# An eight-core attention, SwiGLU and expert kernel: the second query pair moved ahead, a context task from copied rows, and edits at layer norm 3, the router and the bias rows

## The chip, the cores and the metric

One Trainium2 chip; the program runs on its 8 cores, each on 256 of the 2048 rows of x, with no traffic between the cores. The metric is the device time of the slowest core in microseconds.

## What is computed

Two transformer layers on x (4 x 512 x 512, float32), with a context of 4 x 512 x 256:

```
x = x + tanh(g_xattn[0]) * mix0(layernorm(x), ctx)      # softmax attention of ctx with itself, applied to x's columns
x = x + tanh(g_ffn[0])   * swiglu(layernorm(x))         # 512 -> 2 x 2048 -> 512
x = x + tanh(g_xattn[1]) * xattn1(layernorm(x), ctx)    # 16 heads of 128, rmsnorm on q and k, softmax, Wo
x = x + tanh(g_ffn[1])   * moe(layernorm(x))            # 8 experts, top 2 of a router, plus a shared expert
```

xattn1 for a head: q = rmsnorm(h Wq), k = rmsnorm(ctx Wk), v = ctx Wv, softmax(q k^T / sqrt(128)) v, and the heads' outputs times Wo. The router: logits = h gate_w, the two largest of 8 through a softmax are the weights of their experts; each expert adds its bias row b2.

## The kernel before

Every core does its 256 rows (two tiles t = 0, 1 of 128 rows) against all 512 context rows. All products are in float32 parts: a value is split into a high part (written as fp32r by ScalarE) and a low part (the difference, by VectorE or GpSimd), and a product is three matmuls, high x high, high x low and low x high (`three`, L138 to L140). Weights come in 68 tiles of 128 x 1024 through three raw slots (SP's DMA queue, L537) into a ring of four converted tiles: ScalarE makes W_hi (L282), GpSimd (POOL) or VectorE (DVE) W_lo (L287). `tile_after(x)` converts the tile that takes the place of x in the ring; `FIRST_RELEASES` and `SECOND_RELEASES` say in which head, and at which of two places in it, ScalarE does so in the attention.

The order of each engine is written out by hand, in one block for each engine, with semaphores between them. It runs: attention of layer 0, SwiGLU in 8 groups with the projections of the keys (K, KT) of layer 1 filled in between, then `GAP_FILL`, eight context tasks that project the values V (four row blocks each for the last two quarters of the heads) and that fill PE's waits around layer norm 2 and the start of the attention of layer 1, then 16 heads, then layer norm 3, the first expert, the router, and nine more expert groups.

A head h goes through these steps: PE makes its scores (L138 to L140 with `KT`, two row tiles of 512 columns each, waits for the split query `q_lo`); DVE takes the maximum (`maximum`, L974) and multiplies it by the query's scale into a bias (L980, waits for `rq`); ScalarE takes the exponential (L730); DVE divides by the sum (`normalise`, L991, writes XN); PE transposes (`probs_t`, L1258); ScalarE copies the high half (L765), DVE makes the low half (`probs_lo`, L996); PE multiplies with the values (`heads_out`), ScalarE and DVE split the head's output (`head_hi` L736, `head_lo` L1002, in KT), and PE multiplies it with Wo (`out_product`). Queries are made for two heads at a time, a pair: `queries(p, t)` (12 matmuls of 256 columns), ScalarE's copy and square (L713, L720), DVE's sum (L964), POOL's power -0.5 (L573, `rq`), `queries_t` (four transposes, L1237), and the split (L726, L969). From the third pair on the two halves are made three heads and two heads ahead. The second pair is made within head 0: its first half ahead of `probs_t(0)`, its second behind `scores(1)`.

At layer norm 3 the residual (L892), the statistics (L309, L311) and the scaling are on DVE, the sum with epsilon (L315) and the power -0.5 (L317) on POOL, the scaling of row tile 0 on ScalarE (L328). Eight `keep_warm` products of the identity (L1123) are issued between the last output product and the first expert.

The router (L138 to L140 with XTh or XTl and an 8-column stationary KT) is 2 tiles x 4 chunks x 3 = 24 matmuls; its weights and the bias rows B2 are converted in head 8 (L793, L794 on ScalarE, L1034, L1036 on DVE).

```
                for h in range(H):
...
                    probs_t(h)
                    if h + 1 < H:
                        scores(h + 1)
                    if h + QUERY_LEAD < H:
                        queries((h + QUERY_LEAD) // 2, (h + 1) % 2)
                    for product in OUT_FIRST.get(h, []):
                        out_product(*product)
                    if h == 0:
                        heads_out(0)
                    if h % 2 == 0 and h + 2 < H:
                        queries_t(h // 2 + 1)
                    if h:
                        heads_out(h)
```

Behind the loop come the products of `OUT_LAST`: (12, 1), (15, 0), (14, 1), (15, 1), as (head, row tile).

## Time and profile before

| what | us |
|---|---|
| median of three runs | 326.58 |
| the three runs | 325.04, 326.58, 356.86 |
| the profiled execution, its own time | 325.62 |
| span of its slowest core, first to last instruction | 323.9 |
| spans of its eight cores | 322.6 to 323.9 |
| TensorE (PE) busy | 313.5 |
| VectorE (DVE) busy | 228.5 |
| ScalarE (ACT) busy | 217.8 |
| GpSimd (POOL) busy | 149.7 |
| granted TensorE clock of the slowest core | 0.999 |

All rows below are of the slowest core (7). Times in a timeline are microseconds from the span's start: when an instruction starts, how long it takes, engine, line, operation, what it writes and reads, shapes, and in brackets the idle time of that engine ahead of it with what released it. PE's matmuls are pipelined and their ends are modelled, so two successive ones overlap as drawn.

### The profile page before, as it was taken

To read this page: it belongs to the slowest core of one execution; us is meant where nothing else is said; L and a number is where in the kernel's file an instruction comes from. 1 tells how busy PE (TensorE), PEld (TensorE's weight loads), DVE (VectorE), ACT (ScalarE), POOL (GpSimd) and SP (SyncE) were. 2 spreads that over 40 slices of the span, in tenths; PEclk is the share of its full clock that TensorE was granted. 3 is DMA by queue.
4 is the path that set the end of the run, shared out by engine and by line. 5 is a ranking of instruction groups with operands and counts; after the bars stand their busy time and mean duration, and the time that the engine had idled before them with its cause. 6 is when DMAs were issued, how large, how long until landed. Compare 5 with 4: busy or idle time off the path is not lost.

```text
span 323.9 us, 5472 instructions; the slowest of 8 cores (322.6 to 323.9 us)
## 1 busy us (share of the span) xinstructions
PE 313.5 (97%) x2005; PEld 279.4 (86%) x2005; DVE 228.5 (71%) x406; ACT 217.8 (67%) x374; POOL 149.7 (46%) x110
## 2 busy tenths in 40 slices
PE   6899999999999999999999999999999989999996
PEld 5787899989989989888779999998988879899995
DVE  3697668655653654959688888898998556966754
ACT  3596776675676675668768687787776666856541
POOL 2426783295298395470634362543315443253410
PEclk9999999999999999999999999999999999999999
DMA  4923327736527636160230412203200523575701
GB/s 99 267 76 111 131 68 194 211 117 191 179 85 194 164 103 198 66 177 20 68 130 2 130 67 66 100 33 130 67 0 6 161 95 98 168 238 165 238 8 65
DMA packets 11312, 37.92 MB, mean 117 GB/s; under 512 B 1531, under 2 KB 1787, under 8 KB 11286
## 3 DMA queue, kind: packets, MB, share of 16 engines
q1 hardware_dynamic: 11142, 37.32, 37.8%
q8 instruction: 16, 0.26, 0.4%
q10 hardware_dynamic: 144, 0.26, 0.2%
q14 instruction: 10, 0.08, 0.1%
HBM read 37.05 MB, written 0.52 MB: 116 GB/s over the span
## 4 chain that ended last, share of the span: by engine, by line
PE 81%; DVE 6%; ACT 4%; DMA 3%; issue 2%; POOL 2%; SPq 0%; ACTq 0%
PE PS L138 20%; PE PS L139 19%; PE PS L140 19%; PE PS L370 12%; PE PS L1258 4%; PE PS L416 2%; DVE XN L991 2%; PE PS L1177 2%; DMA RAW<-ctx_t 2%; DMA RAW<-wkv 1%; POOL W_lo L287 1%; ACT W_hi L282 1%; ACT PS L730 1%; DVE NMAX L974 1%; PE PS L1237 1%
## 5 line engine op out<-in xcount | busy, mean ns | idle before, releaser
L287 POOL TENSOR_TENSOR W_lo<-RAW,W_hi 128x1024 fp32r<-128x1024 f32 x38 | 92.4, 2437 | 84.8 <-ACT W_hi L282 83.4
L282 ACT ACTIVATE W_hi<-RAW 128x1024 fp32r<-128x1024 f32 x68 | 71.4, 1056 | 15.4 <-PE PS L140 7.8
L138 PE MATMUL PS<-XTh,W_hi 128*128 128x256 f32 x200 | 56.9, 285 | 0.1
L140 PE MATMUL PS<-XTh,W_lo 128*128 128x256 f32 x200 | 56.6, 283 | 0.0
L139 PE MATMUL PS<-XTl,W_hi 128*128 128x256 f32 x200 | 56.6, 283 | 0.0
L287 DVE TENSOR_TENSOR W_lo<-RAW,W_hi 128x1024 fp32r<-128x1024 f32 x30 | 40.2, 1346 | 15.9 <-ACT W_hi L282 15.4
L138 PEld LDWEIGHTS PS<-XTh,W_hi 128*128 128x128 f32 x200 | 38.3, 192 | 1.1 <-DVE XTl L355 0.5
L139 PEld LDWEIGHTS PS<-XTl,W_hi 128*128 128x128 f32 x200 | 38.3, 192 | 0.6
L140 PEld LDWEIGHTS PS<-XTh,W_lo 128*128 128x128 f32 x200 | 38.3, 192 | 0.0
L370 PE MATMUL PS<-W_hi,CTX_OR_PROBS 128*128 128x512 f32 x128 | 34.9, 396 | 0.0
L730 ACT ACTIVATE PS<-PS,NB,RQ 128x512 f32<-128x512 f32 x32 | 24.0, 749 | 12.6 <-DVE NB L980 12.6
L468 POOL TENSOR_TENSOR RK<-SSK,NHALF 128x4 f32<-128x4 f32 x16 | 20.2, 1263 | 24.0 <-DVE SSK L453 24.0
L138 PE MATMUL PS<-W_hi,KT 128*128 128x512 f32 (+1 forms) x74 | 29.0, 392 | 0.3 <-DVE KT L1002 0.3
L139 PE MATMUL PS<-W_lo,KT 128*128 128x512 f32 (+1 forms) x74 | 28.7, 387 | 0.0
L140 PE MATMUL PS<-W_hi,KT 128*128 128x512 f32 (+1 forms) x74 | 28.4, 384 | 0.0
L370 PEld LDWEIGHTS PS<-W_hi,CTX_OR_PROBS 128*128 128x128 f32 x128 | 23.0, 189 | 4.4 <-DVE KT L457 0.3
L991 DVE TENSOR_SCALAR XN<-PS,RSUM 128x512 f32<-128x512 f32 x32 | 24.0, 751 | 1.1
L996 DVE TENSOR_TENSOR CTX_OR_PROBS<-PS,CTX_OR_PROBS 128x512 fp32r<-128x512 f32 x32 | 21.8, 685 | 3.9 <-ACT CTX_OR_PROBS L765 3.8
L573 POOL TENSOR_TENSOR RQ<-VQ,NHALF 128x4 f32<-128x4 f32 x8 | 8.1, 1011 | 35.3 <-DVE VQ L964 35.3
L974 DVE TENSOR_REDUCE NMAX<-PS 128x1 f32<-128x512 f32 x32 | 21.8, 682 | 0.5 <-PE PS L140 0.5
L471 POOL TENSOR_TENSOR WORK<-WORK,RK 128x512 f32<-128x512 f32 x16 | 19.7, 1233 | 1.3
L370 PE MATMUL PS<-W_lo,CTX_OR_PROBS 128*128 128x512 f32 x64 | 19.8, 392 | 0.4 <-POOL W_lo L287 0.4
(170 smaller groups left out, 750.5 us busy)
## 6 DMA issues: line engine op xcount, KB each, us to landing
RAW<-wb SPq DMA_DIRECT2D x24, 512.0 KB, 4.0
RAW<-wd SPq DMA_DIRECT2D x20, 512.0 KB, 3.8
RAW<-wc SPq DMA_DIRECT2D x16, 512.0 KB, 3.8
RAW<-wkv SPq DMA_DIRECT2D x8, 512.0 KB, 4.9
X<-x SPq DMA_DIRECT2D x2, 256.0 KB, 6.0
RAW<-wa SPq DMA_DIRECT2D x1, 256.0 KB, 3.6
RAW<-ctx_t ACTq DMA_DIRECT2D x1, 256.0 KB, 4.0
RAW<-ctx_t SPq DMA_DIRECT2D x1, 256.0 KB, 5.4
```

Of the source, the lines that this page charges most:

```text
L138: nc.tensor.matmul(out, a_hi, b_hi, start=first, stop=False)
L139: nc.tensor.matmul(out, a_hi, b_lo, start=False, stop=False)
L140: return nc.tensor.matmul(out, a_lo, b_hi, start=False, stop=last)
L282: nc.scalar.activation(W_hi[:, i % RING, :], RAW[:, slot, :], ACT.Copy).then_inc(w_hi, 1)
L287: ops.tensor_tensor(W_lo[:, i % RING, :], RAW[:, raw_of(i)[0], :], f32(W_hi[:, i % RING, :]), ALU.subtract).then_inc(w_lo[LO_ON_VECTOR[i]], 1)
L370: last = nc.tensor.matmul(PS[:, KV_BANK[kv_at(task)], :], x[:, c, rows], w[:, c * 512:(c + 1) * 512], start=c == 0 and k == 0, stop=c == C ...
L468: nc.gpsimd.tensor_tensor(RK[:, t, :], SSK[:, t, :], NHALF[:, 0:4], ALU.pow).then_inc(k_rms, 1)
L471: nc.gpsimd.tensor_tensor(k, k, RK[:, t, :].unsqueeze(2).to_broadcast([P, 4, HD]), ALU.mult).then_inc(k_norm, 1)
L730: nc.scalar.activation(PS[:, S_BANK + t, :], PS[:, S_BANK + t, :], ACT.Exp, bias=NB[:, t:t + 1], scale=RQ[:, h // 2 % 2, h % 2, t:t + 1], ...
L974: nc.vector.tensor_reduce(NMAX[:, t:t + 1], PS[:, S_BANK + t, :], AX_X, ALU.max, negate=True).then_inc(c_max, 1)
L991: nc.vector.tensor_scalar(P32[:, t, :], PS[:, S_BANK + t, :], RSUM[:, t:t + 1], None, ALU.mult).then_inc(c_nrm, 1)
L996: nc.vector.tensor_tensor(CP[:, 1, half], PS[:, T_BANK + j, :], f32(CP[:, 0, half]), ALU.subtract).then_inc(c_t_lo, 1)
```

## The change

Seven edits, in the order of the program:

- POOL copies the last 128 context rows (high and low part) into LAST_ROWS ahead of layer norm 2, and the last value task, `GAP_FILL[7]`, reads them from there. LAST_ROWS lies in the memory that B2_RAW takes later; so B2_RAW is cleared after that task, and the transfers of the bias rows go behind the weight tile ("Wo", 2) in SP's queue rather than behind ("Wq", 0).
- Both halves of the second query pair are made right behind the scores of head 0, the second half in the bank that the head outputs use; the pair's transposes and then `GAP_FILL[7]` follow the scores of head 1. ScalarE, DVE and POOL get the matching order; DVE makes the second low half of head 0 behind the maxima of head 1, as in all other heads.
- In head 14 the conversion that follows ("Wq", 7) moves from the first to the second place.
- An output product waits for the low part of the head only ahead of its third matmul.
- At layer norm 3 DVE adds epsilon.
- The router's weights are stacked: 16 stationary columns (high and low part), 16 matmuls, two transposes of 16 rows, and a sum of the two halves (L1084 in the new file) in place of the copy L1063.
- The bias rows are converted among the experts: on ScalarE in group 2, on DVE in group 3.

```diff
-FIRST_RELEASES[14] = [("Wo", 4), ("Wq", 7)]
+FIRST_RELEASES[14], SECOND_RELEASES[14] = [("Wo", 4)], [("Wq", 7)]
...
+        with nc.sbuf_tensor("LAST_ROWS", [P, 2, CC, P], F32R) as LAST_ROWS:
+            pass
         B2_RAW = sb("B2_RAW", [B2_ROWS, D])
...
         def ln_rsqrt(pool, k, t):
-            pool.wait_ge(ln_mv, T * k + t + 1)
-            nc.gpsimd.tensor_scalar(VE[:, t:t + 1], MV[:, t, 1:2], EPS, None, ALU.add).then_inc(ln_ve, 1)
+            if k < 3:
+                pool.wait_ge(ln_mv, T * k + t + 1)
+                nc.gpsimd.tensor_scalar(VE[:, t:t + 1], MV[:, t, 1:2], EPS, None, ALU.add).then_inc(ln_ve, 1)
             pool.wait_ge(ln_ve, T * k + t + 1)
...
+                    stationary = LAST_ROWS[:, k % 2, c, :] if task == GAP_FILL[7] else x[:, c, rows]
+                    last = nc.tensor.matmul(PS[:, KV_BANK[kv_at(task)], :], stationary, w[:, c * 512:(c + 1) * 512],
...
+            if task == GAP_FILL[7]:
+                pe.wait_ge(last_rows, 1)
...
+        GW = KT[:, 4096:4096 + DC * 2 * E].rearrange("p (c e) -> p c e", c=DC)
+        GWh, GWl = GW[:, :, 0:E], GW[:, :, E:2 * E]
...
+        def query_bank(p, t):
+            return O_BANK if (p, t) == (1, 1) else Q_BANK
...
@@ SP's block @@
+                    if tile == ("Wo", 2):
                         sp.wait_ge(b2_zero, 1)
                         for k in range(3):
                             sp.dma_start(B2_RAW[32 * k:32 * k + E + 1, :], b2_in).then_inc(gate_ld, 16)
...
@@ POOL's block @@
                         if which[0] == ("d", SWIGLU_GROUPS - 2):
+                            nc.gpsimd.tensor_copy(LAST_ROWS[:, :, :, :], CP.rearrange("p k (c n) -> p k c n", c=CC)[:, :, :, 3 * P:S]).then_inc(
+                                last_rows, 1)
...
                 tile_after(("Wq", 0))
+                pool.wait_ge(kv_mm, kv_at(GAP_FILL[7]) + 1)
+                nc.gpsimd.memset(B2_RAW[:, :], 0.0).then_inc(b2_zero, 1)
+                query_rms(1)
                 tile_after(("V", 3))
...
@@ ScalarE's block @@
-                kv_scalar(act, GAP_FILL[7])
                 copy_queries(1, 0)
                 square_queries(1, 0)
+                copy_queries(1, 1)
...
                     if h == 0:
-                        copy_queries(1, 1)
+                        split_queries(1)
                         square_queries(1, 1)
+                        kv_scalar(act, GAP_FILL[7])
...
-                        nc.scalar.activation(B2, B2_RAW[:, :], ACT.Copy).then_inc(b2_hi, 1)
...
+                    if g == 2:
+                        nc.scalar.activation(B2, B2_RAW[:, :], ACT.Copy).then_inc(b2_hi, 1)
...
@@ DVE's block @@
-                kv_vector(dve, GAP_FILL[7])
                 query_sums(1, 0)
                 for h in range(H):
                     if h:
                         head_lo(h - 1)
+                    if h == 1:
+                        kv_vector(dve, GAP_FILL[7])
                     probs_lo(h, 0)
-                    if h == 0:
-                        probs_lo(0, 1)
...
+                    probs_lo(h, 1)
                     if h + 1 < H:
                         normalise(h + 1)
+                    if h == 0:
+                        queries_lo(1)
...
                     ln_stats(dve, 3, t)
+                    dve.wait_ge(ln_mv, T * 3 + t + 1)
+                    nc.vector.tensor_scalar(VE[:, t:t + 1], MV[:, t, 1:2], EPS, None, ALU.add).then_inc(ln_ve, 1)
...
+                    if g == 3:
+                        dve.wait_ge(b2_hi, 1)
+                        nc.vector.tensor_tensor(B2[B2_LO], B2_RAW[B2_LO, :], f32(B2[B2_LO]), ALU.subtract).then_inc(b2_lo, 1)
...
@@ PE's block @@
-                    pe.wait_ge(o_lo, h + 1)
+                    pe.wait_ge(o_hi, h + 1)
...
-                    three(nc, PS[:, t, :], hi[:, rows], lo[:, rows], wh[:, w], wl[:, w], h == 0, h == H - 1).then_inc(wo_mm, 1)
+                    nc.tensor.matmul(PS[:, t, :], hi[:, rows], wh[:, w], start=h == 0, stop=False)
+                    nc.tensor.matmul(PS[:, t, :], hi[:, rows], wl[:, w], start=False, stop=False)
+                    pe.wait_ge(o_lo, h + 1)
+                    nc.tensor.matmul(PS[:, t, :], lo[:, rows], wh[:, w], start=False, stop=h == H - 1).then_inc(wo_mm, 1)
...
                 scores(0)
-                kv_tensor(pe, GAP_FILL[7])
                 queries(1, 0)
+                queries(1, 1)
...
-                    if h + QUERY_LEAD < H:
+                    if h and h + QUERY_LEAD < H:
                         queries((h + QUERY_LEAD) // 2, (h + 1) % 2)
...
                     if h == 0:
+                        queries_t(1)
+                        kv_tensor(pe, GAP_FILL[7])
                         heads_out(0)
-                    if h % 2 == 0 and h + 2 < H:
+                    if h and h % 2 == 0 and h + 2 < H:
                         queries_t(h // 2 + 1)
...
                     for c in range(DC):
-                        last = three(nc, PS[0:E, GT_BANK, rows], GWh[:, c, :], GWl[:, c, :], XTh[:, c, rows], XTl[:, c, rows],
-                                     c == 0, c == DC - 1)
+                        for x in (XTh, XTl):
+                            last = nc.tensor.matmul(PS[0:2 * E, GT_BANK, rows], GW[:, c, :], x[:, c, rows],
+                                                    start=c == 0 and x is XTh, stop=c == DC - 1 and x is XTl)
```

DVE from the evacuation behind the normalisation of head 0 to the normalisation of head 1 (V is a value task, VQ the query sums, CTX_OR_PROBS the low halves, NMAX and NB maximum and bias, XN the normalised probabilities). Before:

```order
108 L462 TENSOR_TENSOR V<-PS,V 128x512 x2
109 L964 TENSOR_REDUCE VQ<-SQ_Q 128x2
110 L996 TENSOR_TENSOR CTX_OR_PROBS<-PS,CTX_OR_PROBS 128x512 x2
111 L974 TENSOR_REDUCE NMAX<-PS 128x1
112 L980 TENSOR_SCALAR NB<-NMAX,RQ 128x1
113 L974 TENSOR_REDUCE NMAX<-PS 128x1
114 L980 TENSOR_SCALAR NB<-NMAX,RQ 128x1
115 L987 RECIPROCAL RSUM<-SUMS 128x1
116 L991 TENSOR_SCALAR XN<-PS,RSUM 128x512
```

DVE in the same place of the changed kernel, from the evacuation on to the moved one in head 1 (HIDDEN_OR_QUERIES is the split query, KT the head's output):

```order
108 L469 TENSOR_TENSOR V<-PS,V 128x512
109 L984 TENSOR_REDUCE VQ<-SQ_Q 128x2
110 L1016 TENSOR_TENSOR CTX_OR_PROBS<-PS,CTX_OR_PROBS 128x512
111 L994 TENSOR_REDUCE NMAX<-PS 128x1
...
115 L1016 TENSOR_TENSOR CTX_OR_PROBS<-PS,CTX_OR_PROBS 128x512
...
119 L1011 TENSOR_SCALAR XN<-PS,RSUM 128x512
120 L989 TENSOR_TENSOR HIDDEN_OR_QUERIES<-PS,HIDDEN_OR_QUERIES 128x512
121 L984 TENSOR_REDUCE VQ<-SQ_Q 128x2
122 L1022 TENSOR_TENSOR KT<-PS,KT 128x256
123 L469 TENSOR_TENSOR V<-PS,V 128x512
```

One evacuation and one low half no longer stand ahead of the maxima of head 1; the half comes behind them, the evacuation behind the first head's output.

POOL from the conversions ahead of the first query scale (RQ) to the third scale. Before:

```order
72 L287 TENSOR_TENSOR W_lo<-RAW,W_hi 128x1024 x3
73 L573 TENSOR_TENSOR RQ<-VQ,NHALF 128x4
74 L287 TENSOR_TENSOR W_lo<-RAW,W_hi 128x1024 x2
75 L573 TENSOR_TENSOR RQ<-VQ,NHALF 128x4
76 L287 TENSOR_TENSOR W_lo<-RAW,W_hi 128x1024
77 L573 TENSOR_TENSOR RQ<-VQ,NHALF 128x4
```

POOL in the same place of the changed kernel (B_RAW are the raw bias rows):

```order
72 L290 TENSOR_TENSOR W_lo<-RAW,W_hi 128x1024 x3
73 L586 TENSOR_TENSOR RQ<-VQ,NHALF 128x4
74 L290 TENSOR_TENSOR W_lo<-RAW,W_hi 128x1024
75 L623 MEMSET B_RAW 73x512
76 L586 TENSOR_TENSOR RQ<-VQ,NHALF 128x4
77 L290 TENSOR_TENSOR W_lo<-RAW,W_hi 128x1024 x2
78 L586 TENSOR_TENSOR RQ<-VQ,NHALF 128x4
```

The scale of the second pair has gone ahead of one conversion, and the clearing of the bias rows stands ahead of it.

## Rows read from the trace of the kernel before

**Rows 1.** The page: busy us (share of the span) and instructions of PE.

```profile
PE 313.5 (97%) x2005; PEld 279.4 (86%) x2005; DVE 228.5 (71%) x406; ACT 217.8 (67%) x374; POOL 149.7 (46%) x110
```

**Rows 2.** Busy time by stage: length, PE, PEld, DVE, ACT, POOL, clock, DMA.

```profile
167.00:210.00 43.00, 43.00 (x296) 39.52 (x295) 36.54 (x82) 32.24 (x67) 17.44 (x9) 1.00 0.21 68
...
257.00:263.00 6.00, 4.74 (x35) 3.96 (x34) 4.62 (x12) 3.03 (x6) 1.83 (x5) 1.00 0.29 87
263.00:322.00 59.00, 58.21 (x392) 52.99 (x390) 39.39 (x59) 33.65 (x52) 20.56 (x8) 1.00 0.45 139
```

**Rows 3.** PE's timeline, the five waits of heads 0 to 2.

```profile
150.75 0.98 PE L1258 MATMUL PS<-IDENT,XN 128*128 128x128 f32 x7 [0.18 <-DVE XN L991]
...
156.34 0.66 PE L1237 MATMUL PS<-IDENT,SQ 128*128 128x128 f32 x4 [0.35 <-ACT SQ L713]
...
158.41 0.50 PE L138 MATMUL PS<-KT,HIDDEN_OR_QUERIES 128*128 128x512 f32 x1 [0.37 <-DVE HIDDEN_OR_QUERIES L969]
...
163.85 0.38 PE L138 MATMUL PS<-CTX_OR_PROBS,V 128*128 128x256 f32 x1 [0.26 <-DVE CTX_OR_PROBS L996]
...
165.56 0.98 PE L1258 MATMUL PS<-IDENT,XN 128*128 128x128 f32 x7 [0.46 <-DVE XN L991]
```

**Rows 4.** DVE's timeline from 150 to 166 us, heads 0 to 2.

```profile
150.61 1.28 DVE L462 TENSOR_TENSOR V<-PS,V 128x512 fp32r<-128x512 f32 x2
...
152.13 1.28 DVE L996 TENSOR_TENSOR CTX_OR_PROBS<-PS,CTX_OR_PROBS 128x512 fp32r<-128x512 f32 x2
153.33 0.68 DVE L974 TENSOR_REDUCE NMAX<-PS 128x1 f32<-128x512 f32 x1
...
156.25 0.75 DVE L991 TENSOR_SCALAR XN<-PS,RSUM 128x512 f32<-128x512 f32 x1
...
162.14 0.21 DVE L980 TENSOR_SCALAR NB<-NMAX,RQ 128x1 f32<-128x1 f32 x1 [1.48 <-issue]
...
164.76 0.75 DVE L991 TENSOR_SCALAR XN<-PS,RSUM 128x512 f32<-128x512 f32 x1
```

**Rows 5.** POOL's timeline around layer norm 2 and in head 1.

```profile
132.36 0.22 POOL L315 TENSOR_SCALAR VE<-MV 128x1 f32<-128x1 f32 x1 [4.14 <-DVE MV L311]
...
158.65 2.42 POOL L287 TENSOR_TENSOR W_lo<-RAW,W_hi 128x1024 fp32r<-128x1024 f32 x1 [2.81 <-ACT W_hi L282]
```

**Rows 6.** Timelines of ACT, DVE and PE, heads 8 to 10.

```profile
212.13 0.62 ACT L794 ACTIVATE KT<-B_RAW 73x512 fp32r<-73x512 f32 x1
...
213.32 0.68 DVE L1036 TENSOR_TENSOR KT<-B_RAW,KT 9x512 fp32r<-9x512 f32 x1
...
219.12 0.98 PE L1258 MATMUL PS<-IDENT,XN 128*128 128x128 f32 x7 [0.29 <-DVE XN L991]
```

**Rows 7.** Timelines of ACT, PE and DVE, heads 14 and 15.

```profile
245.80 2.01 ACT L282 ACTIVATE W_hi<-RAW 128x1024 fp32r<-128x1024 f32 x2
...
250.47 0.98 PE L1258 MATMUL PS<-IDENT,XN 128*128 128x128 f32 x7 [0.17 <-DVE XN L991]
...
254.74 0.42 DVE L1002 TENSOR_TENSOR KT<-PS,KT 128x256 fp32r<-128x256 f32 x1 [1.77 <-ACT KT L736]
...
255.31 0.47 PE L138 MATMUL PS<-W_hi,KT 128*128 128x512 f32 x1 [0.33 <-DVE KT L1002]
255.61 0.39 PE L139 MATMUL PS<-W_lo,KT 128*128 128x512 f32 x1
```

**Rows 8.** PE's timeline at the router, first and last of 24 matmuls.

```profile
265.03 0.22 PE L138 MATMUL PS<-XTh,KT 128*8 128x128 f32 x1
...
266.41 0.22 PE L140 MATMUL PS<-XTh,KT 128*8 128x128 f32 x1
```

**Rows 9.** Timelines of DVE, POOL and PE at layer norm 3.

```profile
257.89 0.72 DVE L892 SCALAR_TENSOR_TENSOR X<-PS,TG,X 128x512 f32<-128x512 f32 x1
...
258.07 0.22 POOL L315 TENSOR_SCALAR VE<-MV 128x1 f32<-128x1 f32 x1 [1.32 <-DVE MV L311]
...
262.08 0.36 PE L1347 MATMUL PS<-XTh,W_hi 128*128 128x256 f32 x1 [0.24 <-ACT XTh L396]
```

More of the change, by code:

```diff
@@ L369, in kv_products @@
                 for c in range(CC):
-                    last = nc.tensor.matmul(PS[:, KV_BANK[kv_at(task)], :], x[:, c, rows], w[:, c * 512:(c + 1) * 512],
+                    stationary = LAST_ROWS[:, k % 2, c, :] if task == GAP_FILL[7] else x[:, c, rows]
+                    last = nc.tensor.matmul(PS[:, KV_BANK[kv_at(task)], :], stationary, w[:, c * 512:(c + 1) * 512],
                                             start=c == 0 and k == 0, stop=c == CC - 1 and k == 2)
@@ L512, in build @@
         GS = SQ[:, 50:66].rearrange("p (t e) -> p t e", t=T)
[L513 removed]
+        LGT = SQ[0:2 * E, 128:128 + N]
         LMAX, GSUM = SQ[:, 66:68], SQ[:, 68:70]
@@ L1227, in queries @@
                         w = slice(c * 2 * HD, (c + 1) * 2 * HD)
-                        last = three(nc, PS[:, Q_BANK, t * 2 * HD:(t + 1) * 2 * HD], XTh[:, c, rows], XTl[:, c, rows], wh[:, w],
+                        last = three(nc, PS[:, bank, t * 2 * HD:(t + 1) * 2 * HD], XTh[:, c, rows], XTl[:, c, rows], wh[:, w],
                                      wl[:, w], c == 0, c == DC - 1)
```

32 lines of the change are left out of this document (15 added, 17 removed).

## The prediction

> **What bounds the kernel now.** I read the page's busy line first: TensorE (PE) is busy 313.5 of 323.9 us [rows 1]. Modelled matmul ends overlap the next start, so that share proves little by itself. The table by stages [rows 2] says more. From 167 to 210 us PE is busy 43.00 of 43.00, and there every head has its usual waits, all satisfied in time; the clock is granted in full (1.00) in each stage. From 257 to 263, around the last layer norm, PE is busy 4.74 of 6.00. VectorE (DVE) is the second engine of the attention with 36.54 of 43.00. So this kernel is bound by PE's instruction stream, and a change pays only by removing PE instructions or closing one of PE's few waits.
>
> I then went through PE's timeline for idle time in brackets. Five waits stand between 150 and 166 us, in heads 0 to 2 [rows 3]: 0.18, 0.35, 0.37, 0.26 and 0.46. Because a matmul is drawn 0.16 us longer than its pitch (transposes: 0.27 long, one every 0.11), each costs about 0.16 more than its bracket: 1.62 + 5 x 0.16 = 2.42 us. Then come one wait in head 10 [rows 6], one at head 15 and one at the last output products [rows 7]. These are what the change can reach; the stretches between them hold nothing to win.
>
> **Heads 0 to 2.** Second query pair: no matmul is added or dropped, only moved. Before, the pair's first half ran ahead of the transposes of head 0 and the second behind the scores of head 1; the copy of the second half, the transposes and the split then stood in one line, and PE waited for each link: 156.34 for the copy, 158.41 for the split [rows 3]. Now both halves run right after the scores of head 0, in two banks, and the last context value task (six matmuls of 512 columns) fills in behind the scores of head 1. The wait at 150.75 stays: it is for the normalised probabilities of head 0, and as much work stands ahead of it as before.
>
> DVE [rows 4]: at 150.61 it evacuates two value tasks in 1.28 us, at 152.13 it makes both low probability halves in 1.28, and only at 153.33 comes the maximum of head 1. Now one evacuation (0.64) and one half (0.64) leave that place; the maximum could start at 153.33 - 1.28 = 152.05, but its scores, three matmuls behind the seven transposes of 150.75 (0.75 long, so from 151.5 on), are done about 152.4, so it starts near 152.55, 0.78 earlier. The half comes back behind the second maximum (0.64, less what the exponentials leave open), so the second normalisation starts about 0.37 earlier: it ends 156.63 rather than 156.25 + 0.75 = 157.00. PE's seven transposes behind it start about 156.68 instead of 157.05, and end 0.75 later at 157.45. The split query needs ScalarE's half, made meanwhile, and one DVE subtraction of 512 columns (0.64) after 156.63, so it lands about 157.3, in time. Scores of head 2 thus start at 157.45 instead of 158.41: 0.96 gained.
>
> Then the larger link. At 162.14 DVE waits 1.48 us for the query scale [rows 4]: POOL computes it behind a low-weight subtraction of 2.42 that began at 158.65 and ended at 161.07 [rows 5], in the remaining 1.0 us. Now the scale stands ahead of that subtraction and needs only the vector sums, by estimate at 157.6 (the split's end and one short reduction), so it is ready by 158.7. What takes the wait's place is DVE itself: the moved evacuation (0.64) now stands ahead of the low half of head 1. After the sums DVE waits for ScalarE's copy of head 0, by estimate until 158.0 to 158.3, then makes that copy's low part (0.4), evacuates (0.64) and makes a low half (0.64): it reaches the first maximum of head 2 at about 159.6 to 159.9, and the bias is ready near 160.4 to 160.9 rather than 162.14 + 0.21 = 162.35. The second normalisation keeps its distance to that bias, less what the two exponentials no longer wait for; it ended 164.76 + 0.75 = 165.51, and ends between 163.65 and 164.05. PE's transposes of head 2 then start at 163.7 to 164.1 instead of 165.56: 1.5 to 1.9 gained. From there the engines stand to one another as before. I take **1.6**; bounds 0 (DVE gives it all back) and 2.42 (every wait gone).
>
> Covers: the copy of the last context rows on POOL (128x512) is not in this trace; POOL's subtraction of twice the columns takes 2.42, and POOL is idle 4.14 us ahead of 132.36 in the place where it is put [rows 5], so between 0 and 2.4 of it is hidden: cost 0. Without that cover it would delay the third layer norm, by up to 2.4. Clearing the bias rows moves into a stretch in which POOL waits for the vector sums, ahead of the scale (queued behind it: the scale, then the subtraction): 0. The three bias transfers go behind a later weight load on SP's queue, the one that waits for the subtraction of 158.65; queued behind them is only a load that waits for the next subtraction, and their first use was at 212.13 [rows 6]: 0.
>
> **Head 8.** The bias copy on ScalarE (0.62 at 212.13) and its subtraction on DVE (0.68 at 213.32) go [rows 6]. DVE's next operations then wait for ScalarE's copies of the head and of the probabilities, so by estimate 0.4 of the 0.68 arrives at head 10's second normalisation. PE waits 0.29 + 0.16 = 0.45 there, at 219.12. I take **0.4**, bounds 0 and 0.45. The same two operations come back among the experts, where DVE is busy 39.39 and ScalarE 33.65 of 59.00 us [rows 2]: 0; without cover they cost 0.62 + 0.68.
>
> **Head 14.** Two weight conversions in a row (2.01 us at 245.80) hold up the exponentials of head 15; with one of the two put behind them they start up to 1.0 earlier, but DVE still has the low half of head 14 ahead of the normalisation, so by estimate 0.2 arrives. PE's wait at 250.47 is 0.17 + 0.16 [rows 7]: **0.2**, bounds 0 and 0.33.
>
> **Last output products.** PE waits at 255.31, 0.33 + 0.16, for DVE's low half of head 15, 0.42 from 254.74, itself released by ScalarE's high half just before [rows 7]. Now two of three matmuls need the high half alone; at a pitch of 0.39 - 0.16 = 0.23 they fill 0.46 of the 0.49. All that follows, the layer norm too, hangs on this product: **0.45**, bounds 0 and 0.49.
>
> All 32 output products get one more wait. If a wait in mid-group, though satisfied, kept the next weights (128 columns, 0.11 in [rows 3]) from loading ahead, that would be 32 x 0.11 = 3.5; but 43.00 of 43.00 [rows 2] holds dozens of such waits. I take 0.
>
> **Layer norm 3.** Adding epsilon moves from POOL (0.22 at 258.07) to DVE, where a 128x1 operation takes 0.21 [rows 9, 4]. For row tile 0 that saves one hand-over, about 0.05. But DVE's residual of row tile 1, which began at 257.89, now stands behind the addition and its wait: about 258.15, 0.26 later, and so does tile 1's scale, 0.22 later net. PE's first expert matmul at 262.08 needs tile 0 and the first half of tile 1; about 0.1 of the delay has slack. I book a **loss of 0.1** (from a gain of 0.05 to a loss of 0.3).
>
> **Router.** 24 matmuls from 265.03 to 266.41 start every 0.06 us [rows 8]; 16 remain, with 16 stationary columns rather than 8: 8 x 0.06 = **0.48**. The nearest row for a wider load is the transposes' 128 columns at 0.11 [rows 3], so the bounds are a gain of 0.48 and a loss of 16 x 0.11 - 24 x 0.06 = 0.32; I take the first, since 16 columns are near to 8 and the stream of 128 columns is unchanged. The Trainium skill ("TensorE: Matmul & The Clock Gate", section "LDWEIGHTS (loading the stationary operand)") lets the load grow with the columns, by P / 1.2 ns: an estimate of 6.7 ns more for each of 16, 0.11 in all if none is hidden, and the saving would be 0.37. DVE's sum in place of a copy is as short and PE does not wait for it.
>
> **Sum.** 1.6 + 0.4 + 0.2 + 0.45 - 0.1 + 0.48 = 3.03. The profiled execution took 325.62 us (its span 323.9 and 1.7 around it, untouched): 325.62 - 3.03 = 322.6. The median of the runs shown, 326.58, lies 0.96 above that execution, the lowest, 325.04, 0.58 below.
>
> **Rivals.**
> (A) The loop of maximum, exponential and normalisation is the limit in heads 0 to 2 and the waits come back one link later; the moved evacuation lengthens that loop. For it: DVE is nearly full there. Against it: the 1.48 wait for the scale is no DVE work. Gain 1.43 without the first term: 324.2.
> (B) Every wait named closes and the layer norm costs nothing: 2.42 + 0.45 + 0.33 + 0.49 + 0.48 = 4.2: 321.4. Against it: the wait at 150.75 has no reason to go.
> (C) Slower. PE stands still between the keep-warm products and the first expert, now about 0.1 longer; if the clock fell to 1.2 GHz there, the first expert and the router, from 262.08 to one pitch past 266.41 [rows 9, 8], would take twice their 4.4 us: 325.62 - 3.03 + 4.4 = 327.0. It decides as soon as more than 3.0 us of PE work runs at the lower level. Against it: 257 to 263 shows 1.00 with 1.26 us not busy [rows 2]. The eight keep-warm products and the order of that stretch are unchanged.
> (D) The waits in mid-group cost their 3.5 us: 325.62 - 3.03 + 3.5 = 326.1. Against it: the row named above.
>
> **Chances.** Forecast 0.62, A 0.20, B 0.10, C 0.04, D 0.04. The range 320.9 to 325.2 takes in A and B with 0.3% for the spread of runs and leaves out C and D. A measurement of this kernel can tell about 2% from no change; 2% is 6.5 us, more than all waits and instructions named: faster 0.02, within 2% 0.96, slower 0.02.
>
> **What would show it.** In the new profile: the second transposes of head 2 about 1.6 us earlier than 165.56, DVE's wait for the scale gone, no wait at the query transposes; PE's wait near 219 under 0.1; the last output products without a wait; 16 router matmuls 0.06 apart; the first expert 0.1 later after the residual than before. Wrong would be: a new wait of DVE's or PE's over 0.5 in heads 1 to 3, router matmuls 0.09 apart, a clock under 1.00 after 255, or POOL's copy pushing the third layer norm.

## The result, and the profile after

Six executions each: 321.84 us (median; 321.36 to 323.12) after the change, 325.24 before (the profiled execution, 325.62, counted in place of one of 356.86). The ratio is 0.9895, with a 95% interval of 0.9873 to 0.9916. Such executions, in which several cores show a granted clock of 0.98 or less (where the cores are on record) and take far longer, are left out here and below. So the change makes the kernel about 1% faster: 3.4 us, where 3.03 were forecast, and 322.6 was forecast for the time.

The profiled execution after the change (its own time 323.12, span 321.4 on core 4, the slowest) has a longer start than the one before: core 4's first score product of head 0 starts at 146.99, the median of the cores at 145.36 (before 145.47; core 7, from which the rows ahead of the prediction are, at 146.01). Its times below are therefore 0.98 later than the same work in [rows 3 to 9] where nothing was gained. Because of such starts, the span of a single execution says little about a change of 3 us. What can be compared is the distance between two instructions on one core. The table has such distances, from the starts of these instructions in the trace: the first score product of head 0, the last of the eight transposes of a head's probabilities, the first keep-warm product behind the output products, the first transposes of layer norm 3, the first expert product, the first router product, the product behind the router, the last matmul. Each is the median of the eight cores; except where a clock is spoken of below, the cores differ by 0.05 us at most in a stretch and by 0.1 in the whole.

| stretch | before | after | gained | forecast |
|---|---|---|---|---|
| first score product to transposes of head 0 | 5.45 | 5.45 | 0 | 0 |
| to head 1 | 6.31 | 5.97 | 0.34 | |
| to head 2 | 8.51 | 6.76 | 1.75 | 1.6 with the line above |
| to head 9 (seven heads) | 47.23 | 47.23 | 0 | 0 |
| to head 10 | 6.32 | 5.97 | 0.35 | 0.4 |
| to head 14 (four heads) | 25.09 | 25.10 | -0.01 | 0 |
| to head 15 | 6.22 | 5.97 | 0.25 | 0.2 |
| to the end of the output products | 6.27 | 5.81 | 0.46 | 0.45 |
| to the first transposes of layer norm 3 | 2.75 | 2.60 | 0.15 | |
| to the first expert product | 1.87 | 2.11 | -0.24 | -0.1 with the line above |
| to the router | 2.95 | 2.94 | 0 | 0 |
| router | 1.44 | 0.95 | 0.49 | 0.48 |
| to the last matmul | 54.46 | 54.46 | 0 | 0 |
| all | 174.87 | 171.32 | 3.55 | 3.03 |

The page after the change, PE's line and the chain by engine. The answer to [rows 1]: eight matmuls fewer, PE's busy time as before, in a span that is shorter.

```profile
PE 313.5 (98%) x1997; PEld 280.4 (87%) x1997; DVE 228.8 (71%) x408; ACT 217.1 (68%) x374; POOL 150.2 (47%) x109
...
PE 91%; DVE 4%; ACT 2%; DMA 2%; issue 1%; POOL 0%; DVEq 0%
```

Busy time by stage after the change, core 4, columns as in [rows 2]. The middle heads are as full as before; from 255 to 261, around layer norm 3, PE has still 1.35 us to spare.

```profile
150.00:167.00 17.00, 16.63 (x110) 14.61 (x109) 15.54 (x35) 13.82 (x29) 8.62 (x5) 1.00 0.31 92
167.00:210.00 43.00, 43.00 (x296) 39.46 (x295) 36.35 (x81) 33.10 (x69) 17.43 (x9) 1.00 0.23 76
...
255.00:261.00 6.00, 4.65 (x35) 3.89 (x34) 5.07 (x13) 3.39 (x6) 1.39 (x3) 1.00 0.27 87
```

PE's timeline after the change in heads 0 to 3, what is left of the five waits of [rows 3]. The query transposes (153.93) follow on the scores without a wait, the scores of head 2 (158.43) follow on the transposes of the probabilities, and what PE waits for now is the second half of a head's probabilities (157.69; that of head 2 comes 0.18 late, too little for a bracket).

```profile
153.93 0.60 PE L1264 MATMUL PS<-IDENT,SQ 128*128 128x128 f32 x4
154.29 1.18 PE L375 MATMUL PS<-W_hi,LAST_ROWS 128*128 128x512 f32 x4
...
157.69 0.98 PE L1285 MATMUL PS<-IDENT,XN 128*128 128x128 f32 x7 [0.23 <-DVE XN L1011]
158.43 0.47 PE L138 MATMUL PS<-KT,HIDDEN_OR_QUERIES 128*128 128x512 f32 x1
```

DVE's timeline after the change, head 1 to head 2, the answer to [rows 4]. The wait of 1.48 for the scale is gone; from 157.56 on DVE has 0.21 us without work until the second maximum is made.

```profile
157.56 0.68 DVE L989 TENSOR_TENSOR HIDDEN_OR_QUERIES<-PS,HIDDEN_OR_QUERIES 128x512 fp32r<-128x512 f32 x1
158.15 0.41 DVE L984 TENSOR_REDUCE VQ<-SQ_Q 128x2 f32<-128x258 f32 x1
158.77 0.42 DVE L1022 TENSOR_TENSOR KT<-PS,KT 128x256 fp32r<-128x256 f32 x1 [0.21 <-ACT KT L754]
159.11 0.68 DVE L469 TENSOR_TENSOR V<-PS,V 128x512 fp32r<-128x512 f32 x1
159.71 0.68 DVE L1016 TENSOR_TENSOR CTX_OR_PROBS<-PS,CTX_OR_PROBS 128x512 fp32r<-128x512 f32 x1
160.31 0.68 DVE L994 TENSOR_REDUCE NMAX<-PS 128x1 f32<-128x512 f32 x1
161.02 0.21 DVE L1000 TENSOR_SCALAR NB<-NMAX,RQ 128x1 f32<-128x1 f32 x1
...
163.65 0.75 DVE L1011 TENSOR_SCALAR XN<-PS,RSUM 128x512 f32<-128x512 f32 x1
```

POOL's timeline after the change, the answer to [rows 5]: the copy of the last context rows takes 0.61 and POOL then still waits 3.58 us for layer norm 2; the scale is made at 158.64, ahead of the subtractions.

```profile
129.16 0.61 POOL L611 CAST LAST_ROWS<-CTX_OR_PROBS 128x512 fp32r<-128x512 f32 x1
133.35 0.22 POOL L319 TENSOR_SCALAR VE<-MV 128x1 f32<-128x1 f32 x1 [3.58 <-DVE MV L314]
...
156.77 0.53 POOL L623 MEMSET B_RAW<- 73x512 f32 x1
158.64 1.02 POOL L586 TENSOR_TENSOR RQ<-VQ,NHALF 128x4 f32<-128x4 f32 x1 [1.35 <-DVE VQ L984]
159.63 4.76 POOL L290 TENSOR_TENSOR W_lo<-RAW,W_hi 128x1024 fp32r<-128x1024 f32 x2
```

PE's timeline after the change around layer norm 3 and at the router, the answers to [rows 9] and [rows 8]: 16 router products from 262.90 on, 0.06 apart, as the 24 were. New is the wait of 0.23 at 258.95, for DVE's scaling of row tile 1.

```profile
257.84 0.66 PE L343 MATMUL PS<-IDENT,XN 128*128 128x128 f32 x4 [0.88 <-ACT XN L332]
258.33 0.39 PE L1147 MATMUL PS<-IDENT 128*128 128x128 f32 x2
258.95 0.76 PE L389 MATMUL PS<-IDENT,XN 128*128 128x128 f32 x4 [0.23 <-DVE XN L383]
259.95 0.36 PE L1379 MATMUL PS<-XTh,W_hi 128*128 128x256 f32 x1 [0.24 <-ACT XTh L401]
...
262.90 0.22 PE L1421 MATMUL PS<-XTh,KT 128*16 128x128 f32 x1
262.96 0.22 PE L1421 MATMUL PS<-XTl,KT 128*16 128x128 f32 x1
...
263.79 0.22 PE L1421 MATMUL PS<-XTl,KT 128*16 128x128 f32 x1
```

### The profile page after: what moved, and what is told of

It reads as the page before. It is cut to its first block, busy times and chain, and to the rows that moved or that the text cites. A ratio compares the mean times of both kernels' runs of the same rounds, so it can differ in the third digit from the quotient of the medians.

```text
span 321.4 us, 5457 instructions; the slowest of 8 cores (318.7 to 321.4 us)
## 1 busy us (share of the span) xinstructions
PE 313.5 (98%) x1997; PEld 280.4 (87%) x1997; DVE 228.8 (71%) x408; ACT 217.1 (68%) x374; POOL 150.2 (47%) x109
## 4 chain that ended last, share of the span: by engine, by line
PE 91%; DVE 4%; ACT 2%; DMA 2%; issue 1%; POOL 0%; DVEq 0%
PE PS L138 19%; PE PS L140 19%; PE PS L139 19%; PE PS L375 12%; PE PS L1285 5%; PE PS L1311 2%; PE PS L423 2%; PE PS L1312 2%; PE PS L1314 2%; PE PS L1201 2%; DMA RAW<-ctx_t 2%; PE PS L1158 2%; DVE XN L1011 1%; PE PS L1167 1%; PE PS L1264 1%; DVE NMAX L994 1%
## 5 line engine op out<-in xcount | busy, mean ns | idle before, releaser
L375 PE MATMUL PS<-W_hi,CTX_OR_PROBS 128*128 128x512 f32 x124 | 33.8, 396 | 0.0
L375 PEld LDWEIGHTS PS<-W_hi,CTX_OR_PROBS 128*128 128x128 f32 x124 | 22.3, 189 | 4.2 <-DVE KT L464 0.3
L460 DVE TENSOR_REDUCE SSK<-SQ 128x4 f32<-128x516 f32 x16 | 11.0, 690 | 12.7 <-ACT SQ L447 12.7
L783 ACT ACTIVATE CTX_OR_PROBS<-PS 128x512 fp32r<-128x512 f32 x32 | 17.4, 598 | 2.8 <-PE PS L1285 2.2
L375 PE MATMUL PS<-W_lo,CTX_OR_PROBS 128*128 128x512 f32 x62 | 19.0, 390 | 0.0
L138 PE MATMUL PS<-CTX_OR_PROBS,V 128*128 128x256 f32 x64 | 18.6, 290 | 0.0
```

Of the source, the lines that this page charges most:

```text
L138: nc.tensor.matmul(out, a_hi, b_hi, start=first, stop=False)
L375: last = nc.tensor.matmul(PS[:, KV_BANK[kv_at(task)], :], stationary, w[:, c * 512:(c + 1) * 512], start=c == 0 and k == 0, stop=c == CC - ...
```

## Experiments

Twelve kernels, each one edit away from the kernel before or after (one has two). The theory: the gain is a sum of separate waits, each closed by its own edit. "Stretch" means a line of the table above.

### Heads 0 to 2: POOL's order or PE's

**scale_alone**, on the kernel before:

```
                 tile_after(("Wq", 0))
+                query_rms(1)
                 tile_after(("V", 3))
                 for h in range(H):
-                    if h % 2 and h + 1 < H:
+                    if h > 1 and h % 2 and h + 1 < H:
```

> The kernel before with one edit: POOL computes the scale of the second query pair ahead of the subtraction that it stood behind. PE's moved pair is not in it. Read from the last transposes of head 1 to those of head 2 (median of the cores): 8.51 us before, 6.76 after the whole change. Theory (two causes, each with its own waits): DVE's 1.48 us wait goes, and with it PE's waits at 163.85 and 165.56, 0.26 + 0.46 + 2 x 0.16 = 1.04, so 7.5 us there, head 1 unchanged at 6.31, and the time 325.2 - 1.0 = 324.2. Rival 1 (POOL's order is nearly all of it): 6.8 us there. Rival 2 (PE's moved pair is all of it, DVE's work fills the hole): 8.5 us there and no gain.

Measured: head 1 6.31, head 2 7.15 (1.36 gained); 324.0 us, ratio to before 0.996 (0.9928 to 0.9992).

**scale_late**, on the changed kernel:

```
-                query_rms(1)
                 tile_after(("V", 3))
+                query_rms(1)
```

> The changed kernel with one edit: POOL's scale of the second pair stands behind the subtraction again. Same stretch, 6.76 us after the change. Theory: the subtraction can begin when ScalarE's half is done (158.47 on core 4), takes 2.4, then the scale 1.0, so DVE's first bias of head 2 is at 161.8 rather than 161.02: 0.8 us later, and all of it arrives at PE, which already waits 0.18 there: 7.55 us, time 321.8 + 0.8 = 322.6; head 1 keeps its 5.97. Rival 1 (POOL's order is nearly all): 8.5 us. Rival 2 (PE's pair is all): 6.8 us.

Measured: head 1 5.96, head 2 7.76, 1.00 more than with the whole change; 323.26 us for 322.6 expected, ratio to before 0.9912 (0.9878 to 0.9946). DVE's wait is back, as is POOL's order; core 4, DVE and then POOL (an "issue" wait here is the one for the scale, which ends at 158.87 + 1.03):

```profile
158.27 0.68 DVE L994 TENSOR_REDUCE NMAX<-PS 128x1 f32<-128x512 f32 x1
159.99 0.21 DVE L1000 TENSOR_SCALAR NB<-NMAX,RQ 128x1 f32<-128x1 f32 x1 [1.04 <-issue]
```

```profile
156.50 2.41 POOL L290 TENSOR_TENSOR W_lo<-RAW,W_hi 128x1024 fp32r<-128x1024 f32 x1 [1.25 <-ACT W_hi L285]
158.87 1.03 POOL L586 TENSOR_TENSOR RQ<-VQ,NHALF 128x4 f32<-128x4 f32 x1
```

What follows: neither rival holds, though POOL's order is the larger part. It alone gives 1.36, PE's moved pair alone (with the orders of ScalarE and DVE that go with it) 0.34 + 0.75 = 1.09, both 2.09; they share 0.36, since either removes part of the same last wait. The pair alone does what it is for and then meets the scale. The theory's sizes were too small, 1.0 for 1.36 and 0.8 for 1.00. The reason of the first is in how the two waits were priced, from the timeline of PE in the kernel before (core 4):

```profile
162.15 0.28 PE L140 MATMUL PS<-CTX_OR_PROBS,V 128*128 128x256 f32 x1
162.69 0.39 PE L138 MATMUL PS<-CTX_OR_PROBS,V 128*128 128x256 f32 x1 [0.26 <-DVE CTX_OR_PROBS L996]
162.91 0.28 PE L139 MATMUL PS<-CTX_OR_PROBS,V 128*128 128x256 f32 x1
163.03 0.28 PE L140 MATMUL PS<-CTX_OR_PROBS,V 128*128 128x256 f32 x1
...
163.63 0.30 PE L1258 MATMUL PS<-IDENT,XN 128*128 128x128 f32 x1
164.40 0.98 PE L1258 MATMUL PS<-IDENT,XN 128*128 128x128 f32 x7 [0.47 <-DVE XN L991]
```

Products here start every 0.12. The wait puts 0.54 between two of them, 0.42 too much, which is the bracket and 0.16. But the next one comes 0.22 later, not 0.12: another 0.10. The bracket and 0.16 is the price of the late instruction alone. Counted so, from start to start, the second transposes of head 2 on this core hold 0.66 and 0.06 behind it, and the first transpose 0.13 with no bracket at all, as a stand (time in which PE starts nothing) under 0.16 is hidden by the length that is drawn. Together 0.42 + 0.10 + 0.13 + 0.66 + 0.06 = 1.37, against 1.36 measured.

**evac_later**, on the changed kernel: `kv_vector(dve, GAP_FILL[7])` goes from ahead of `probs_lo(1, 0)` to behind the two `maximum(2, t)`.

> The changed kernel with DVE's evacuation of the moved value task behind the maxima of head 2 rather than ahead of the low half of head 1. Theory (DVE is full from the split of the second pair to the second normalisation of head 2, so the order of its work there decides nothing): from the transposes of head 1 to those of head 2 6.76 us still, within 0.05. Rival (the evacuation holds up the loop of maximum, exponential and normalisation): the remaining wait of 0.18 goes, 6.6 us. Other rival (the product that needs the evacuated bank now waits): 6.9 us or more.

Measured: head 2 6.94. The second rival holds. The first output product of row tile 1 now waits for the bank that the evacuation frees; PE, core 0:

```profile
160.31 0.39 PE L1314 MATMUL PS<-W_hi,KT 128*128 128x512 f32 x1
160.89 0.47 PE L1311 MATMUL PS<-W_hi,KT 128*128 128x512 f32 x1 [0.18 <-DVE V L469]
```

That start is 0.34 late and the next one 0.07 more. In return the stand for the second half of the probabilities is gone, which in the changed kernel, from start to start on the same core, is 0.18 and 0.06 behind it: 0.41 - 0.24 = 0.17 of the 0.18 lost. Whether DVE's order decides anything by itself can't be read from this run, since PE came late for another reason.

### One undone at a time

**low_first**, on the changed kernel:

```
-                    pe.wait_ge(o_hi, h + 1)
+                    pe.wait_ge(o_lo, h + 1)
```

> The changed kernel with the output products waiting for the low half of the head ahead of their first matmul again. From the second transposes of head 15 to the end of the last output product: 6.27 us before, 5.81 after. Theory (the wait of 0.33 + 0.16 is what the two matmuls on the high half cover, nothing else): 6.27, and no other stretch changes by more than 0.03. Rival (the 32 waits in mid-group cost or give something in every head): heads 3 to 9, 47.23 us, change too, by up to 14 x 0.11 = 1.5.

Measured: 6.27; seven heads 47.25 and every other stretch within 0.02. So the covered wait is all of this term. Against the rival this run says nothing, since its products keep the wait ahead of their third matmul too. What does is the table: the kernel before has no such wait, the changed one has 14 in heads 3 to 9, and both take 47.23. Waits in mid-group that are met in time cost nothing.

**router_24**, on the changed kernel: the router as `three(...)` with `GWh` and `GWl` again, 8 rows of logits copied and transposed, no sum of two halves.

> The changed kernel with the router as 24 matmuls of 8 stationary columns again (the high and low rows stay interleaved in memory). From the first router product to the next expert's first: 1.44 us before, 0.95 after. Theory (the number of matmuls alone counts, each starts 0.06 behind the last, whatever the columns): 1.44. Rival (part of the 0.49 is the load of narrow columns out of two separate blocks, which is not brought back here): between 0.95 and 1.4.

Measured: 1.44; no other stretch changed, but for a core whose clock fell (see below). Between 8 and 16 columns the number of products alone counts.

**rows_head8**, on the changed kernel: the two lines for B2 go from expert groups 2 and 3 back to head 8.

> The changed kernel with the two conversions of the bias rows back in head 8, transfers left where the change puts them. From the second transposes of head 9 to those of head 10: 6.32 us before, 5.97 after; experts (from the end of the router to the last matmul) 54.46 in both. Theory: 6.32 again, the experts 54.46 still, since DVE and ScalarE have room there. Rival (part of the 0.35 came from heads that run earlier, or from the transfers moved off an earlier place): below 6.2.

Measured: to head 10 6.32, experts 54.45.

**both_first14**, on the changed kernel:

```
-FIRST_RELEASES[14], SECOND_RELEASES[14] = [("Wo", 4)], [("Wq", 7)]
+FIRST_RELEASES[14] = [("Wo", 4), ("Wq", 7)]
```

> The changed kernel with both weight conversions of head 14 ahead of the exponentials of head 15 again. From the second transposes of head 14 to those of head 15: 6.22 us before, 5.97 after. Theory: 6.22. Rival (the bias rows' or the products' edits made this gain): 5.97 to 6.1.

Measured: 6.22, all else as after the change. So four terms, 0.46, 0.49, 0.35 and 0.25, each come back whole with its own edit undone and move no other stretch.

### Layer norm 3, and TensorE's clock behind it

**ln3_split**, on the changed kernel:

```
-            if k < 3:
+            if k < 3 or t == 0:
                 pool.wait_ge(ln_mv, T * k + t + 1)
...
-                    dve.wait_ge(ln_mv, T * 3 + t + 1)
-                    nc.vector.tensor_scalar(VE[:, t:t + 1], ...
+                    if t:
+                        dve.wait_ge(ln_ve, T * 3 + t)
+                        dve.wait_ge(ln_mv, T * 3 + t + 1)
+                        nc.vector.tensor_scalar(VE[:, t:t + 1], ...
```

> The changed kernel with the addition of epsilon for row tile 0 of the last layer norm back on POOL, that of row tile 1 left on DVE. From the last output product to the first transposes 2.75 before, 2.60 after; from there to the first expert product 1.87 and 2.12; in all 4.62 and 4.72. Theory (DVE's addition for tile 0 saves tile 0 a hand-over but holds up the residual of tile 1, on which the first expert depends): first transposes back at 2.75, the first expert 0.25 earlier than after, 4.47 in all, time 0.25 below the changed kernel's. Rival (the first expert hangs on tile 0's chain, by way of ScalarE): 0.15 later, 4.87 in all.

Measured: 2.75 and 1.82, 4.57 in all; 321.48 us, ratio to before 0.9861 (0.983 to 0.9893). The theory has the sign: 0.14 below the changed kernel's 4.71, and 0.05 below the kernel before. The size is half of what was expected, since the rival's chain is close behind: PE now has both transposes early and waits, at 258.10, for ScalarE alone, which copies row tile 1 right behind row tile 0. PE, core 4:

```profile
256.28 0.66 PE L343 MATMUL PS<-IDENT,XN 128*128 128x128 f32 x4 [1.03 <-ACT XN L332]
256.77 0.39 PE L1149 MATMUL PS<-IDENT 128*128 128x128 f32 x2
257.10 0.76 PE L389 MATMUL PS<-IDENT,XN 128*128 128x128 f32 x4
258.10 0.36 PE L1381 MATMUL PS<-XTh,W_hi 128*128 128x256 f32 x1 [0.24 <-ACT XTh L401]
```

In four of the traces of these kernels (scale_late, evac_later, router_24, rows_head8) five cores in all needed 4.43 or 4.44 us from the first expert product to the router, where all other cores need 2.94 or 2.95. One of them is core 0 of rows_head8; here are its windows and those of core 1 of the same execution, which lie 1.0 later (columns as in [rows 2], the clock is the third number from the end):

```profile
core 0: us, PE busy (x) PEld busy (x) DVE busy (x) ACT busy (x) POOL busy (x), PEclk, DMA share, GB/s
255.30:257.90 2.60, 1.64 (x10) 1.09 (x10) 1.77 (x6) 1.55 (x3) 0.56 (x1) 1.00 0.22 90
257.90:260.02 2.12, 1.90 (x10) 1.93 (x11) 1.99 (x4) 1.34 (x3) 0.70 (x1) 0.62 0.00 0
260.02:262.00 1.98, 1.98 (x12) 1.98 (x12) 0.00 (x0) 0.00 (x0) 1.98 (x1) 0.55 0.58 159
262.00:264.50 2.50, 2.50 (x31) 2.48 (x30) 0.21 (x1) 1.66 (x5) 0.12 (x1) 1.00 0.61 221
...
core 1: us, PE busy (x) PEld busy (x) DVE busy (x) ACT busy (x) POOL busy (x), PEclk, DMA share, GB/s
...
258.90:261.02 2.12, 1.88 (x16) 1.89 (x16) 2.04 (x4) 1.40 (x3) 0.65 (x1) 1.00 0.00 0
```

And the first expert products of core 0, PE's timeline, with the wait ahead of the half transposes:

```profile
257.12 0.76 PE L389 MATMUL PS<-IDENT,XN 128*128 128x128 f32 x4 [0.23 <-DVE XN L383]
258.12 0.35 PE L1377 MATMUL PS<-XTh,W_hi 128*128 128x256 f32 x1 [0.24 <-ACT XTh L401]
...
258.43 0.41 PE L1377 MATMUL PS<-XTh,W_hi 128*128 128x256 f32 x1
258.64 0.41 PE L1378 MATMUL PS<-XTh,W_lo 128*128 128x256 f32 x1
```

The products start every 0.21 rather than 0.12, from the third on for 3.4 us: the clock is at the lower of its two levels (1.2 GHz; the granted clock is 0.55 of full speed from 260.02 to 262.00, the rise included). 16 products are 0.095 late each, 1.5 us. Ahead of it TensorE had stood still 1.06 us for the normalised row tile 0, then 0.40 us for row tile 1, then 0.41 for ScalarE's copy. (These stands are start to start, less the usual pitch.) In the kernel before the middle one is 0.15, in ln3_split 0.10. A core with such a stretch shows a mean clock of 0.995 in its record, which every execution has, traced or not. The Trainium skill ("TensorE: Matmul & The Clock Gate", section "A second HAM failure mode: psum-queue depth-cycling") tells of a kernel whose clock swings between its two levels because TensorE stands still shortly and often between groups of products; the two pitches here agree with it, and each fall here is a single one. Two runs asked for the cause:

**warm_three**, on the changed kernel, and **before_unwarmed**, on the kernel before (the second number is that of the keep-warm products between the first transposes and the half transposes):

```
-WARM_UP, KEEP_WARM = 9, (7, 1)
+WARM_UP, KEEP_WARM = 9, (7, 3)
```

```
-WARM_UP, KEEP_WARM = 9, (7, 1)
+WARM_UP, KEEP_WARM = 9, (7, 0)
```

> The changed kernel with two more keep-warm products between the first transposes of the last layer norm and the half transposes, where TensorE stands still for 0.40 us. What is asked: so far 13 of 144 records of a core in kernels with both additions of epsilon on DVE show a granted clock of 0.995 with a span some 1.5 us longer, and none of 160 in kernels with row tile 0's on POOL, where that stand is 0.10 to 0.15; in four of the five traced the clock is near half from the first expert product on, for 3.5 us. Theory (the longer stand ahead of the half transposes makes the clock fall there): the products fill the stand, none or at most one of the 48 or so records shows 0.995, the first expert starts as before this edit (2.11 behind the first transposes, at most 0.1 more), time 321.3 to 321.6. Rival (the falls have another cause, as chance or the shorter way from the heads): about 4 of 48 records, time as the changed kernel's, 321.8.

> The kernel before with one edit: no keep-warm product between the first transposes of the last layer norm and the half transposes, so that TensorE stands there some 0.2 longer, about as long as in the changed kernel (0.40). Theory (that stand is the cause): records of cores with a granted clock of 0.995 and 1.5 us more appear, some 4 of 48, though nothing else of the change is in; from the first transposes to the first expert 1.87 still. Rival (something else in the change is the cause): none of 48.

Records of a core at a clock of 0.995:

| kernels | the stand, us | records at 0.995 |
|---|---|---|
| before, scale_alone, ln3_split, ln_square | 0.10 to 0.15 | 1 of 328 |
| after, and its variants but those named | 0.40 | 14 of 152 |
| before_unwarmed | 0.37 | 21 of 88 |
| warm_three | none | 0 of 48 |

By executions, as several cores can fall in one, these are 1 of 41, 11 of 19, 9 of 11 and 0 of 6. Both theories hold: the falls go where the stand is filled, with nothing else changed (first expert product 2.11 behind the first transposes, as before that edit), and come, more often than expected, where a product is taken out of the kernel before, whose distances stay as they were (1.87, all 174.91). Of the before_unwarmed cores at 0.995 the two that were traced show 4.43 and 4.44 in that stretch. What the runs do not separate is this stand and the sum of the three, since both edits change both: the sum (median of the cores) is 1.70 us in ln3_split and 1.75 in before, 1.85 in after, 1.96 in before_unwarmed and 1.45 in warm_three, and the falls follow it as well, even from the second row to the third. The time of before_unwarmed is not told from that of before (ratio 1.0015, 0.9994 to 1.0037): a fall of 1.5 us counts only on a core that is not well ahead at the start. The time of warm_three missed what was expected (322.39 for 321.3 to 321.6; ratio 0.9886, 0.9862 to 0.9911): with no clock under 0.999 its slowest cores reached spans of 321.4, by their starts.

### What is left in the heads

**square_later**, on the changed kernel:

```
                         copy_queries((h + QUERY_LEAD) // 2, 1)
-                        square_queries((h + QUERY_LEAD) // 2, 1)
                     if h + 1 < H:
                         exps(h + 1, 1)
+                    if 0 < h < H - QUERY_LEAD and h % 2 == 0:
+                        square_queries((h + QUERY_LEAD) // 2, 1)
```

> The changed kernel with ScalarE's squares of the even heads put behind the second exponential of the next head (0.42 us of ScalarE work moved behind it). It reaches what the change left: heads 11 and 13 take 6.47 us each, 0.39 more than their work of 6.08, since the second half of the probabilities comes late. Theory: the second exponential starts 0.42 earlier, both gaps close, 6.1 us each, 0.7 to 0.8 gained in all, heads 3 to 9 unchanged at 47.23; time 321.8 - 0.75 = 321.1. Rival (the squares' sums or the scale come late in return, and the wait moves to the next head): no gain, or a loss of up to 0.4 for each.

Measured: heads 11 and 13 6.26 and 6.27 (0.2 gained each), heads 12 and 14 5.96 (0.12 each, not expected), heads 3 to 9 47.25; from the first score product to the last matmul 170.69, 0.63 less; 321.69 us for 321.1 expected, ratio to before 0.9868 (0.9829 to 0.9906). The rival falls. The 6.1 expected for heads 11 and 13 was wrong because these stretches hold the four query transposes of the head ahead of them, which the even ones don't. What went are stands without a bracket. From the first of the eight transposes of head 11 to the score product behind them it was 225.05 - 223.87 = 1.18 us in the changed kernel, and is 222.87 - 222.08 = 0.79 here; core 4, PE, the changed kernel and then this one:

```profile
223.87 1.24 PE L1285 MATMUL PS<-IDENT,XN 128*128 128x128 f32 x8
225.05 0.50 PE L138 MATMUL PS<-KT,HIDDEN_OR_QUERIES 128*128 128x512 f32 x1
```

```profile
222.08 1.04 PE L1286 MATMUL PS<-IDENT,XN 128*128 128x128 f32 x8
222.87 0.47 PE L138 MATMUL PS<-KT,HIDDEN_OR_QUERIES 128*128 128x512 f32 x1
```

**ln_square**: both edits, ln3_split and square_later.

> The changed kernel with the two edits that helped: epsilon of row tile 0 added on POOL, the squares of the even heads behind the second exponential. Theory (separate waits add up): from the first score product to the last matmul 171.32 us after the change, less 0.14 (measured with the first edit alone) and 0.65 (with the second): 170.53; time about 320.9, and no core at a clock of 0.995. Rival (the two overlap, or the shorter heads bring a new wait at the layer norm): 170.7 or more.

Measured: 170.56, as the sum (170.53), and no clock under 0.999. Ratio to before 0.9873 (0.9849 to 0.9897): faster than the kernel before. That it is faster than the changed kernel is shown by the distances (0.76 less on every core) and not by the times: the median is 322.21, for 320.9 expected. In the profiled execution the first score product starts at 147.28 on the slowest core, 5, and at 144.74 to 146.12 on the others.

## Why the prediction was right, and where it was not

- **The sum.** 3.55 for 3.03 by the distances, 3.40 by the medians. The forecast of 322.6 is 0.76 above the median: 0.38 because the profiled execution of before, against which the sum was made (325.62), lies that much above the median of before (325.24), 0.52 from the sum, and -0.14 that the distances don't account for (the starts scatter by more, see below).
- **Heads 0 to 2: mis-sized, 2.09 for 1.6.** This term carries nearly the whole error. Head 1 was right (0.34 for 0.37), so was the start of the scores of head 2: 158.43 - 0.98 = 157.45, as forecast. What failed is the step "After the sums DVE waits for ScalarE's copy of head 0, by estimate until 158.0 to 158.3": DVE goes on at 158.77 - 0.98 = 157.79, the three operations behind it take 1.54 us and not 1.68, so the first maximum of head 2 starts at 159.33 (for 159.6 to 159.9), and the second normalisation ends at 163.65 + 0.75 - 0.98 = 163.42 (for 163.65 to 164.05). The mechanism, two links in a row with DVE as the next limit, was shown by scale_alone and scale_late. The upper bound of 2.42 was too low as well, as its price of a wait misses the late instruction behind it and stands without a bracket: 2.09 were gained, and at the second transposes of heads 1 and 2 PE still waits 0.40 and 0.18 from start to start, 2.67 in all.
- **Head 8** 0.35 for 0.4, **head 14** 0.25 for 0.2, **last output products** 0.46 for 0.45, **router** 0.49 for 0.48, each shown by its own undoing. At the router the alternative sum by the Trainium skill ("TensorE: Matmul & The Clock Gate", section "LDWEIGHTS (loading the stationary operand)"), 0.37, is not what the trace shows: with 16 columns the products start every 0.06, as with 8, so whatever the load takes is hidden.
- **Covers.** POOL's copy took 0.61, hidden with 3.58 to spare; the clearing and the conversions among the experts cost nothing (54.46).
- **Layer norm 3.** The loss of 0.1 came out (0.09), but not by its parts. Row tile 0's transposes start 0.15 earlier, not 0.05. Counted from the first keep-warm product, row tile 1's scaling on DVE starts 0.10 later (3.24 us for 3.14), not 0.22, and all of it arrives at the first expert, where 0.1 was taken to have slack. That the sum came out is partly luck. (The -0.24 of the table counts from the earlier transposes: 0.15 + 0.09.)
- **Between the waits.** "The stretches between them hold nothing to win" was wrong for heads 11 to 14: they show no bracket, and square_later gained 0.65 there. The change does not touch them, so the sum did not suffer.
- **Rivals A, B and D** did not come. A's loop is there, but as the small rest named above. By the time alone, 321.84, B's 321.4 is nearer than 322.6; what decides against B are the distances, 3.55 for its 4.2, and its own objection held: the wait for the first normalised probabilities stayed. (The lower end of the range, 320.9, leaves B 0.5 us and not the 0.3% of the text, which would be 320.4.) D fell by the seven heads, 47.23 before and after.
- **Rival C was put aside for a wrong reason.** Its mechanism is there: the clock does fall at the first expert, and the edit at layer norm 3 is what makes it frequent. The argument against it was the clock of 1.00 in one trace and that the eight keep-warm products were unchanged. Their number is, but the change moved the work around them, so that TensorE stands 0.40 rather than 0.15 at one place. The price was too high, 1.5 and not 4.4 us, and it strikes some cores in some executions: two of the six times after the change, 322.01 and 322.53, are those of a core at 0.995. So "a clock under 1.00 after 255", which the prediction named as a sign of being wrong, is absent from the one trace after the change, while two of the 48 core records tell of a fall, whose place was not traced.

## What to carry to other kernels

Where one engine is the bound, list its waits and price each from the start-to-start distances around it, the instruction behind the late one too, and look for stands in these distances as well, since one shorter than the drawn overlap (0.16 us here) has no bracket; edits at separate waits add up, two at the same chain do not. A scalar step of another engine that stands behind a long operation in its queue can hold the whole loop, and takes one line to move. Where keep-warm products are tuned, every edit that shifts the work between them must be looked at for where TensorE then stands still, on all cores and in several executions, because one trace may not show the fall.

## What was not expected of the hardware

- Distances on a core repeat to 0.1 us over the cores of a traced execution from the first score product on, but for the falls of the clock (170.51 to 170.59 on the eight cores of ln_square). What scatters is the start: 144.2 to 147.3 us to the first score product (147.5 on the core of low_first named below). The time is that of the slowest of eight, so 1 to 2 us of it are the start's. Its cause was not looked for.
- A stand of TensorE that is some 0.25 us longer took the share of core records with a fallen clock from 1 of 328 to 14 of 152 and 21 of 88, the last without a change in the distances between stages. Why it strikes one core and not the next stays open.
- In one trace (core 2 of low_first) a mean clock of 0.995 lies at the start of the program, and the stretch behind layer norm 3 is as usual, so the 0.995 alone does not name the place; of the eight such records that were traced, seven have it behind layer norm 3.
